# A mixture of 15 experts computed on gathered blocks of 128 routed pairs of all batches, in place of every token of one batch at a time

### What is the reference?

```python
def _L1_ffn_ref(hidden_states, router_w, router_bias, expert_gate_w, expert_up_w, expert_down_w, conv_w, ...):
    flat = hidden_states.reshape(b * s, h)
    logits = (flat @ router_w).astype(jnp.float32) + router_bias
    probs = jax.nn.softmax(logits, axis=-1)
    top_w, top_i = jax.lax.top_k(probs, TOPK)                      # TOPK = 2 of E = 16
    norm_w = top_w / (jnp.sum(top_w, axis=-1, keepdims=True) + 1e-06)
    combine = jnp.sum(jax.nn.one_hot(top_i, E, dtype=norm_w.dtype) * norm_w[..., None], axis=1)
    routed = combine[:, E - 1:E] * flat
    for e in range(E - 1):                                         # weights 256x128, 256x128, 128x256
        y = jax.nn.silu(flat @ expert_gate_w[e]) * (flat @ expert_up_w[e]) @ expert_down_w[e]
        routed = routed + combine[:, e:e + 1] * y
    ...                                                            # gate: causal convolution, 3 taps
    shared = jax.nn.silu(gate) * (hidden_states @ shared_up_w) @ shared_down_w
    return shared + routed
```

### What was edited?

The four mixture stages are replaced by three stages that run once, ahead of the loop over batches. `mixture_route_stage` normalizes the tokens of all batches and stores them in DRAM, computes the shared unit and the identity expert, ranks the routed pairs (two per token), and scatters the token ids of all pairs into a table in DRAM with 32 indirect DMAs; it also works out, for each of 46 blocks, its expert and its first slot. `experts_stage` takes 46 blocks of 128 pairs; each block loads 128 ids, gathers 128 token rows, copies the 384 KB of its expert's weights, and stores 128 result rows in DRAM. The number 46 is fixed by the largest possible padding. `return_stage` gathers the results of batch 0 and adds them; those of batches 1 to 3 are gathered and added inside the causal attention stage of the batch before. The gate and up weights are laid out in one array on the host. The constant stage also fills the new table. Of the new code the statistics, the transposes, the logits, the choice of the top two, the shared unit and the plan of the blocks are left out below; they do the same arithmetic as the functions above.

```diff
--- before.py
+++ after.py
@@ -41,6 +41,10 @@
 SPARE = E2 * TOKENS
 SLOTS2 = SPARE + BLOCKS * BLOCK
 DROPPED = E2 * CAPACITY
+EXPERTS1 = E1 - 1
+BLOCK1 = P
+BLOCKS1 = (2 * TOKENS + EXPERTS1 * (BLOCK1 - 1)) // BLOCK1
+SLOTS1 = EXPERTS1 * TOKENS + BLOCKS1 * BLOCK1
...
@@ -424,6 +430,9 @@
                     nc.vector.tensor_tensor(out, rows[:, :, :, 0:DK],
                                             k["recip"][:].unsqueeze(3).to_broadcast([P, NT, HG, DK]),
                                             ALU.mult).then_inc(k["divided"], 1)
+                    if following:
+                        dve.wait_ge(here[u], 32)
+                        add_results(nc, m, link, k["got"], following[0], u)
 
         @block.gpsimd
         def _(pool):
@@ -448,6 +457,8 @@
 
                     nc.gpsimd.affine_select(out=blk, in_=blk, compare_op=ALU.is_ge, fill=0.0, base=0,
                                             pattern=[[0, 2], [1, P]], channel_multiplier=-1).then_inc(k["masked"], 1)
+                    if following and u % 3 == 2 and u // 3 < 2 * NT:
+                        gather_result(nc, m, k["got"], here, following[1], following[0], u // 6, u // 3 % 2)
 
...
@@ -598,133 +609,466 @@
...
+def mixture_route_stage(nc, m, w, tokens, table, early, later):
...
+    order = Order()
+    for n, step in enumerate(
+            "stat0 root0 apply0 stat1 turn0 logits0 gate0 stat2 stat3 root1 choose0 apply1 up0 turn1 rank0 place0 apply2 "
+            "logits1 choose1 turn2 rank1 silu0 place1 apply3 logits2 choose2 down0 turn3 rank2 add0 place2 logits3 "
+            "choose3 gate1 rank3 up1 place3 plan0 silu1 gate2 down1 up2 add1 silu2 gate3 down2 up3 add2 silu3 down3 "
+            "add3 rows0".split()):
+        order.put(n, step[:-1], int(step[-1]))
+    order.close()
+    STEPS, upto = order.steps, order.upto
...
+    with Stage(nc, "cmix", sems, bufs, True) as (block, k):
         @block.sync
         def _(sp):
...
+            for dst, src in early:
+                sp.dma_start(dst, src).then_inc(k["early"], 16)
+            for kind, b, _ in STEPS:
+                if kind == "apply":
+                    sp.wait_ge(k["applied"], b + 1)
+                    sp.dma_start(batch_rows(tokens, b), k["n"][:, b]).then_inc(k["copied"], 16)
+                    for dst, src in later[b::B]:
                         sp.dma_start(dst, src).then_inc(k["later"], 16)
...
+            sp.wait_ge(k["copied"], 16 * B)
+            if early:
+                sp.wait_ge(k["early"], 16 * len(early))
+            sp.wait_ge(k["later"], 16 * len(later))
...
+                elif kind == "place":
+                    dve.wait_ge(k["rexp"], b + 1)
+                    wt, own = k["wt"], k["own"]
+                    link(v.tensor_reduce(k["sum"][:], k["ex"][:, :, 0:E1], AX_X, ALU.add))
+                    link(v.tensor_scalar(k["sum"][:], k["sum"][:], 1e-6, 1.0, ALU.mult, ALU.add))
+                    link(v.tensor_tensor(k["sum"][:], k["sum"][:], k["ex"][:, :, E1], ALU.add))
+                    link(v.reciprocal(wt[:, :, 0], k["sum"][:]))
+                    link(v.tensor_tensor(wt[:, :, 1], wt[:, :, 0], k["ex"][:, :, E1], ALU.mult))
+                    link(v.tensor_tensor(own[:], wt[:], k["hot"][:, :, :, E1 - 1], ALU.mult))
+                    v.tensor_tensor(m.comb1[:, mine(b)], own[:, :, 0], own[:, :, 1], ALU.add)
+                    v.tensor_tensor(m.pair_weights1[:, mine(b), :], wt[:], own[:], ALU.subtract)
+                    v.tensor_tensor(k["base"][:], k["used"][:], m.first_slots1[:], ALU.add)
+                    dve.wait_ge(k["ranked"], b + 1)
+                    ranks = m.ps[:, BANK_RANKS, 0:(NT + 1) * E1].rearrange("p (t e) -> p t e", t=NT + 1)
+                    link(v.tensor_tensor(k["used"][:], k["used"][:], ranks[:, NT], ALU.add))
+                    link(v.tensor_tensor(k["place"][:], ranks[:, 0:NT], over(k["base"][:], NT), ALU.add))
+                    link(v.tensor_tensor(k["hot"][:], k["hot"][:],
+                                         k["place"][:].unsqueeze(2).to_broadcast([P, NT, 2, E1]), ALU.mult))
+                    link(v.tensor_reduce(k["slots"][:, mine(b), :], k["hot"][:], AX_X, ALU.add))
+                    link(v.tensor_copy(k["targets"][:, mine(b), :], k["slots"][:, mine(b), :]))
+                    dve.sem_inc(k["slotted"], 1)
...
+            for kind, b, _ in STEPS:
+                if kind == "place":
+                    pool.wait_ge(k["slotted"], b + 1)
+                    for t in range(b * NT, (b + 1) * NT):
+                        for c in range(2):
+                            g.indirect_dma_start(
+                                out=table[:, :],
+                                out_offset=bass.IndirectOffsetOnAxis(ap=k["targets"][:, t, c:c + 1], axis=0),
+                                in_=m.token_ids[:, t:t + 1], in_offset=None).then_inc(k["scattered"], 16)
+            pool.wait_ge(k["scattered"], 16 * choices)
...
+def experts_stage(nc, m, gate_up, down_w, tokens, table, results):
+    RX, RW, RO = 4, 3, 4
+    bufs = (("ids", [P, RX], I32), ("xg", [P, RX, D], F32), ("xt", [P, 2, DC, P], F32), ("wg", [P, RW, DC, 2, I1], F32),
+            ("wd", [P, RW, D], F32), ("th", [P, 2, P], F32), ("ga", [P, 2, P], F32), ("hid", [P, 2, P], F32),
+            ("res", [P, RO, D], F32))
+    sems = ("ids0 ids1 ids2 ids3 xg0 xg1 xg2 xg3 load0 load1 load2 st0 st1 st2 st3 step turned xt_out gated tanhed hidden "
+            "down added")
+    BANK_GATE, BANK_DOWN = 2, 5
+    with Stage(nc, "expert", sems, bufs, True) as (block, k):
+        ids_in, x_in = [k[f"ids{r}"] for r in range(RX)], [k[f"xg{r}"] for r in range(RX)]
+        loaded, stored = [k[f"load{r}"] for r in range(RW)], [k[f"st{r}"] for r in range(RO)]
+        @block.sync
+        def _(sp):
+            def load_ids(i):
+                slot = sp.value_load(m.block_slot1[0:1, i:i + 1], min_val=0, max_val=SLOTS1 - BLOCK1)
+                if i >= RX:
+                    sp.wait_ge(x_in[i % RX], 16 * (i // RX))
+                sp.dma_start(k["ids"][:, i % RX:i % RX + 1], table[bass.ds(slot, BLOCK1), :]).then_inc(ids_in[i % RX], 16)
+            def load_weights(i):
+                e = sp.value_load(m.block_expert1[0:1, i:i + 1], min_val=0, max_val=EXPERTS1 - 1)
+                if i >= RW:
+                    sp.wait_ge(k["down"], i - RW + 1)
+                one = bass.ds(e, 1)
+                sp.dma_start(k["wg"][:, i % RW], gate_up[one].rearrange("o p c g i -> p (o c) g i"))\
+                    .then_inc(loaded[i % RW], 16)
+                sp.dma_start(k["wd"][:, i % RW], down_w[one].rearrange("o p d -> p (o d)")).then_inc(loaded[i % RW], 16)
+            def store(i):
+                sp.wait_ge(k["added"], i + 1)
+                sp.dma_start(results[i * BLOCK1:(i + 1) * BLOCK1, :], k["res"][:, i % RO, :])\
+                    .then_inc(stored[i % RO], 16)
+            for i in range(3):
+                load_ids(i)
+            for i in range(RW - 1):
+                load_weights(i)
+            for i in range(BLOCKS1):
+                if i + 3 < BLOCKS1:
+                    load_ids(i + 3)
+                if i + RW - 1 < BLOCKS1:
+                    load_weights(i + RW - 1)
+                store(i)
+            for r in range(RO):
+                sp.wait_ge(stored[r], 16 * len(range(r, BLOCKS1, RO)))
+        @block.gpsimd
+        def _(pool):
+            for i in range(BLOCKS1):
+                pool.wait_ge(ids_in[i % RX], 16 * (i // RX + 1))
+                if i >= RX:
+                    pool.wait_ge(k["turned"], i - RX + 1)
+                nc.gpsimd.indirect_dma_start(
+                    out=k["xg"][:, i % RX, :], out_offset=None, in_=tokens[:, :],
+                    in_offset=bass.IndirectOffsetOnAxis(ap=k["ids"][:, i % RX:i % RX + 1], axis=0))\
+                    .then_inc(x_in[i % RX], 16)
+        @block.tensor
+        def _(pe):
+            def turn(i):
+                pe.wait_ge(x_in[i % RX], 16 * (i // RX + 1))
+                if i >= 2:
+                    pe.wait_ge(k["xt_out"], i - 1)
+                for c in range(DC):
+                    ins = nc.tensor.transpose(m.ps[:, i % 2, c * P:(c + 1) * P], k["xg"][:, i % RX, c * P:(c + 1) * P],
+                                              m.ident[:])
+                ins.then_inc(k["turned"], 1)
+            def gate(i):
+                pe.wait_ge(loaded[i % RW], 32 * (i // RW + 1))
+                pe.wait_ge(k["xt_out"], i + 1)
+                if i >= 3:
+                    pe.wait_ge(k["hidden"], i - 2)
+                for g in range(2):
+                    for c in range(DC):
+                        ins = nc.tensor.matmul(m.ps[:, BANK_GATE + i % 3, g * P:(g + 1) * P], k["wg"][:, i % RW, c, g, :],
+                                               k["xt"][:, i % 2, c, :], start=(c == 0), stop=(c == DC - 1))
+                ins.then_inc(k["gated"], 1)
+            def down(i):
+                pe.wait_ge(k["hidden"], i + 1)
```

(211 more changed lines are left out.)

136 lines of the change are left out of this document (111 added, 25 removed).

### Where does the old version spend its time?

How to read it: one execution, slowest core, us unless ns; L and a number is a source line. 1 busy time by engine, 2 the same in 40 slices (tenths; PEclk the granted TensorE clock), 3 DMA queues, 4 the chain that set the end, 5 groups by cost and what they waited for, 6 DMA issues and landing times. The chain is left out here.

```text
span 2491.2 us, 25750 instructions
## 1 busy us (share of the span) xinstructions
PE 1867.3 (75%) x8310; PEld 1101.7 (44%) x8310; DVE 1113.7 (45%) x3402; ACT 700.2 (28%) x1052; POOL 554.2 (22%) x991
## 2 busy tenths in 40 slices
PE   6798899999797759666966695729999943333994
PEld 3233333333354335423542353218888842222773
DVE  3566666666455645464545554521110135552111
ACT  2466555665411321131113111402222200001220
POOL 3435445531000210031012002232222011113302
PEclk8999999999998769777977696859999965555997
DMA  5543332232020402150213123126555611112442
GB/s 157 65 63 40 40 53 40 40 53 27 23 71 27 52 28 66 23 42 28 76 24 31 34 70 37 18 68 201 188 181 187 192 40 34 34 34 96 145 129 79
DMA packets 175094, 176.65 MB, mean 71 GB/s; under 512 B 24039, under 2 KB 163180, under 8 KB 174960
## 3 DMA queue, kind: packets, MB, share of 16 engines
q1 hardware_dynamic: 163087, 157.37, 28.0%
q0 software_dynamic: 9440, 15.28, 2.4%
q10 hardware_dynamic: 2432, 2.36, 0.3%
HBM read 120.68 MB, written 15.07 MB: 54 GB/s over the span
## 5 line engine op out<-in xcount | busy, mean ns | idle before, releaser
L1865 DVE TENSOR_REDUCE ctxat_mx<-banks 128x1 f32<-128x512 f32 x512 | 333.7, 686 | 190.6 <-PE banks L1643 190.0
L1813 ACT ACTIVATE ctxat_probs<-banks 128x1024 f32<-128x1024 f32 x256 | 260.9, 1023 | 175.8 <-PE banks L1664 171.1
L1094 PE MATMUL banks<-mx_w,mx_hidden 128*128 128x256 f32 (+1 forms) x1120 | 251.2, 383 | 4.0 <-ACT mx_hidden L1107 1.2
L1082 PE MATMUL banks<-mx_xt,mx_w 128*128 128x256 f32 (+1 forms) x992 | 238.3, 399 | 9.1 <-DMA mx_b<-in_m_b 9.1
L1107 ACT ACTIVATE mx_hidden<-banks,mx_b 128x256 f32<-128x256 f32 (+1 forms) x248 | 120.8, 487 | 439.2 <-PE banks L1082 439.2
L1094 PEld LDWEIGHTS banks<-mx_w,mx_hidden 128*128 128x128 f32 (+1 forms) x1120 | 203.1, 184 | 45.8 <-ACT mx_hidden L1107 10.1
L121 PE MATMUL banks<-ident,n 128*128 128x128 f32 x160 | 39.4, 428 | 235.5 <-DVE n L112 235.5
L1082 PEld LDWEIGHTS banks<-mx_xt,mx_w 128*128 128x128 f32 x992 | 191.0, 193 | 51.6 <-issue 13.8
L1643 PE MATMUL banks<-ctxat_ks,ctxat_qs 99*128 99x512 bf16 x512 | 188.7, 387 | 30.3 <-DVE ctxat_mx L1865 25.7
L1664 PE MATMUL banks<-ctxat_qs,ctxat_ks 101*128 101x512 bf16 x512 | 154.1, 383 | 3.4 <-DMA ctxat_qs<-ctxat_mt 2.9
L1116 DVE COPY mx_xt<-banks 128x512 f32<-128x512 f32 (+1 forms) x31 | 22.5, 726 | 279.0 <-PE banks L1068 279.0
(11 more groups left out here) (428 smaller groups left out, 2870.4 us busy)
## 6 DMA issues: line engine op xcount, KB each, us to landing
mx_w<-in_m_w SPq DMA_DIRECT2D x62, 1024.0 KB, 5.1
ctxat_ks<-ctxat_kp SPq DMA_DIRECT2D x96, 128.0 KB
ctxat_qs<-ctxat_qp SPq DMA_DIRECT2D x96, 128.0 KB, 4.5
results<-mx_res SPq DMA_DIRECT2D x62, 128.0 KB, 1.7
cmix_wg<-in_gate_w SPq DMA_DIRECT2D x60, 128.0 KB, 2.2
cmix_wu<-in_up_w SPq DMA_DIRECT2D x60, 128.0 KB, 2.3
cmix_wd<-in_down_w SPq DMA_DIRECT2D x60, 128.0 KB, 2.3
at_ks<-at_kp SPq DMA_DIRECT2D x48, 128.0 KB, 6.8
```

Source lines behind the costliest of these rows:

```text
L1082: ins = nc.tensor.matmul(m.ps[:, 2 + n % 4, 0:rows], k["w1"][:, i % 2, c, f * P:(f + 1) * P], k["xt"][:, i % 2, c, :], start=(c == 0), sto ...
L1094: ins = nc.tensor.matmul(m.ps[0:tiles[t], 6 + u % 2, 0:D], k["hidden"][:, i % 2, f, starts[t]:starts[t] + tiles[t]], k["w2"][:, i % 2, f, ...
L1813: nc.scalar.activation(k["probs"][:, u % 4, :, :], m.ps[:, at:at + 2, :], ACT.Exp)\
L1865: v.tensor_reduce(k["mx"][:, g % 2, n // HG % NT, n % HG:n % HG + 1], m.ps[:, u % 2, :], AX_X, ALU.max)\
```

### What were the times without the change?

| | |
|---|---|
| time, median of 3 runs | 2490.92 us (2490.91 to 2493.6) |
| the profiled execution's own time | 2492.78 us |
| its span | 2491.2 us |
| granted TensorE clock, mean | 0.848 of full speed |
| TensorE busy | 1867.3 us (75%) |
| VectorE busy | 1113.7 us (45%) |
| ScalarE busy | 700.2 us (28%) |
| GpSimd busy | 554.2 us (22%) |
| DMA, mean over the span | 71 GB/s |

### Faster or slower?

Run time went down by 3.0%.

| | before | after |
|---|---|---|
| time, median | 2492.06 us | 2415.44 us (2412.45 to 2420.85, 4 runs) |
| ratio to before | | 0.9695, 95% interval 0.9676 to 0.9713 |
| span of the profiled execution | 2491.2 us | 2414.7 us |
| TensorE busy | 1867.3 us | 1686.6 us |
| granted clock, mean | 0.848 | 0.812 |

The account below looks back on a forecast made before the run. It took a DMA chain from store through ids and gather to bound the 46 blocks at 4.7 us each; 2491 - 411 + 90 + 216 + 20 + 15 + 10 = 2431 us, given as 2425 us, range 2355 to 2470.

Parts of the forecast that it names:

- The four old mixture stages take 411 us, all removed: Mixture stages before: the second lasts 103 us, so the four take about 411 us, all removed by the change.
- The routing stage takes 90 us: New routing stage: four times 23 us of norm, logits and shared unit, batch overlap offset by 32 scatters, 90 us.
- A DMA chain, not TensorE and not the weights, bounds the blocks: The 46 blocks: a block's ids load queues behind an earlier block's store; this chain bounds them, 9.4 us for two blocks.
- The turn is 9.4 us, a block 4.7 us, 216 us in all: Blocks: issues 0.8, ids 2.4, gather 3.1, turn to signals 3.1 us; 9.4 us per two blocks, 216 us in all.
- The 2.3 us of matmuls a block: Blocks: TensorE's matmuls need about 2.3 us a block, taken from a row of the old mixture stage.
- The weights land inside that time: Blocks: weights, fetched anew per block, land within the 4.7 us that the DMA chain gives a block.
- Return stage and stage ends 20 us; gathers in attention 15 us: Return stage with eight gathers, plus stage ends: about 20 us; gathers and adds in three attention stages: about 5 us each.
- Location and attention lose 10 us to a lower clock: Location and attention stages: without a dense mixture ahead of them, they may lose 10 us.
- the 0.77 of the forecast's row: Attention before: granted clock 0.77, against 0.91 in the dense mixture, cited for the possible 10 us loss.

### Why was the prediction right, and which of its steps were off?

The main cause of the gain: in the kernel before, every token went through 15 experts, and this lay fully on the path. With those units left out the old kernel took 311 us less (2178.6 us, one run). The change puts in their place 46 blocks that take 242 us, a return stage of 14 us, and gathers and additions inside attention that cost 10 to 15 us. Doing the router, norms and shared unit of all batches in one stage gave another 21 us: 113.8 us in the old kernel with its experts left out, 92.6 us in the new routing stage. Together 424 us became 349 us.

- *The four old mixture stages take 411 us, all removed.* They took 424.3 us. I measured a stage from its first instruction to its last matmul, 103 us, and the next stage starts 3 us later. Right in kind, 13 us small.
- *The routing stage takes 90 us: four times the 23 us that an old stage spends beside its experts, with nothing gained on balance by merging.* 92.6 us, but by luck: without their experts the four old stages took 113.8 us, 28.4 each, and merging them gained 21 us. The two misses cancel. TensorE was busy for 62 us of 93; the last scatter was issued by 747.7 us, and VectorE's own work ended the stage at about 771 us.
- *A DMA chain, not TensorE and not the weights, bounds the blocks; two blocks pass in one turn of it.* Right, and shown: with ids loaded 7 blocks ahead in place of 3, and nothing else changed, a block fell from 5.27 to 4.43 us and the kernel to 2373.8 us. With 43 of the 46 weight copies left out and the ids as they are, it stayed at 2410.0 us.
- *The turn is 9.4 us, a block 4.7 us, 216 us in all.* This is the term that was mis-sized: the stage took 242.4 us. Between the first and the last store a block took 5.02 us on average, a turn 10.0 us, which makes 14 of the 26 us missed; the other 12 us are the start and the end of the stage, which 46 times 4.7 us leaves out (13.0 us before the first store, 3.4 us after the last). One turn read in the timeline, 10.52 us: 1.08 us from a store's issue to the issue of the ids (0.8 forecast), 2.21 us to the gather's start (2.4), 3.49 us to the transposes (3.1), and 3.74 us to the next store (3.1). The last part is long because TensorE ran at the lower of its two clock levels in it (granted clock 0.50 from 874.0 to 878.5 us): the gate and up matmuls of a block took 1.92 us there, 1.06 us at 1.00, where ids came early and the weight copies were left out. I took the matmuls from a dense stage, whose clock a stage full of waits doesn't get. The 2.3 us of matmuls a block, which the sum does not use, do not follow from that stage's row alone; they were 2.95 us a block in the changed kernel and 1.68 us with ids early and 43 weight copies left out.
- *The weights land inside that time.* True by little: once the ids were 7 blocks ahead, TensorE waited 85 us for weights between 785 and 960 us. With weights 5 blocks ahead too, the kernel took 2336.9 us with every byte still copied, and a block 3.54 us.
- *Return stage and stage ends 20 us; gathers in attention 15 us.* 13.9 us for the return stage. With the gathers and additions in attention left out the kernel took 2402.5 us, so they cost 10 to 15 us.
- *Location and attention lose 10 us to a lower clock.* This step failed. With its gathers the stretch took 536.6 us against 535.5 before, so apart from them it gained about 9 to 14 us. In the first attention stage the granted clock was 0.76, and 0.78 before; the 0.77 of the forecast's row has the end of a location stage in it. The old kernel without its dense experts had attention stages of the same sum, 365.5 us in one run, so density ahead of them is not what matters. What shortened those of batches 1 to 3 is open: the copies of queries landed in a median of 8.2 us against 9.9, but also in 8.1 in the old kernel without experts, whose attention was not shorter.

The forecast came within 10 us because misses cancel, which is luck. The sum forecast was 2431 us (given as 2425); 13 us more were removed, 30 us less came with the return and the location and attention stages, 29 us more with routing and blocks, and 2 us lay outside: 2415 us.

### What carries over to other kernels?

When a dense stage is replaced by many small gathered blocks, price a block by the longest loop through the queue that issues its loads: store, ids, gather, first matmul, last copy, next store, divided by the blocks that one turn lets pass. Then look for the next loop: here two ran side by side, so issuing the ids early gave 39 us of the stage, leaving out 43 of 46 weight copies 6 us, and both together 143 us. Then add what the stage takes before its first store and after its last, 16 us here. Lead time (deeper rings, loads issued ahead of the store that they would queue behind) bought 79 us without one byte less moved; price matmuls in a stage of waits at the clock that such a stage has.

### What did the runs show of the hardware?

- Once transfers were issued early, 384 KB of weights, a gather and a store per block moved at 185 GB/s with a DMA share of 0.65. SyncE's own issuing then set the pace: 3.17 us in the turn shown for four DMA issues of 0.33 to 0.43 us, each load of a slot or expert number into a register adding about 0.75 us (gaps of 0.73 and 0.78 us ahead of the two issues that need one).
- Over the blocks, with the same 552 matmul instructions, the granted clock was 0.65 in the changed kernel, 0.78 with the ids ahead, 0.85 with ids and weights ahead, and 0.90 with the ids ahead and the weights left out; their busy time was 136, 112, 100 and 77 us.
